# Where VectorE reads TensorE's convolution and output items within a step of the state-space scan

### Which function is being tuned?

```python
def _mamba(x, ...):                       # DI, DS, DC, DR = 256, 16, 4, 64
    xh, z = split(x @ in_proj.T)
    xc = silu(conv_b + sum(xp[:, k:k + Ls, :] * conv_w[:, k] for k in range(DC)))
    dt, Bm, Cm = split(xc @ x_proj.T)
    delta = softplus(dt @ dt_w.T + dt_b)
    # per channel d and state s, over time:
    #   h = h * exp(delta * A) + (delta * xc) * B ;  y = sum_s h * C
    y = (y + xc * Dsk) * silu(z)
    return y @ out_proj.T
h = x + mamba_f(x) + flip(mamba_b(flip(x)))
```

### What was edited?

VectorE's read of an X or O item goes behind the second half scan of its step; the other kinds stay between the halves. Instructions and waits are the same, only their order on VectorE differs.

```diff
-                if e and ENDS[e - 1] is not None:
-                    item_v(*ENDS[e - 1])
+                it = ENDS[e - 1] if e else None
+                behind = it is not None and it[0] in ("X", "O")
+                if it is not None and not behind:
+                    item_v(*it)
                 scan_chunk(e, 1)
+                if behind:
+                    item_v(*it)
                 if e == GATES_AT:
```

### What does the profiler show before the change?

One profiled execution on the slowest core, in us unless ns is written; L12 is line 12 of the kernel. 1 busy time (PEld: TensorE's weight loads), 2 busy tenths in 40 slices (PEclk: granted clock), 3 DMA queues, 4 the chain that ended last, 5 costly groups with the idle time before them and its releaser, 6 DMA issues.

```text
span 592.2 us, 9186 instructions
## 1 busy us (share of the span) xinstructions
PE 496.3 (84%) x3346; PEld 409.9 (69%) x3346; DVE 470.3 (79%) x707; ACT 438.9 (74%) x835; POOL 338.7 (57%) x161
## 2 busy tenths in 40 slices
PE   3578999939898999889987996798875678999997
PEld 2246867838785688777965676687764665898696
DVE  5866877899988886798889987989999998646422
ACT  2459888979988699999686799989787641752250
POOL 3104667768969688696895779777676671100000
PEclk9898999969998999899999997999899799956999
DMA  8030212212331221133121221222262122000101
GB/s 258 0 115 37 70 73 72 87 32 97 114 110 40 103 72 72 71 112 112 72 72 71 72 96 56 72 107 72 90 196 80 65 86 92 0 1 2 35 1 37
DMA packets 18237, 44.77 MB, mean 76 GB/s; under 512 B 1360, under 2 KB 7632, under 8 KB 17936
## 3 DMA queue, kind: packets, MB, share of 16 engines
q1 hardware_dynamic: 18192, 44.18, 22.0%
HBM read 42.61 MB, written 1.57 MB: 75 GB/s over the span
## 4 chain that ended last, share of the span: by engine, by line
PE 42%; ACT 24%; DVE 24%; issue 6%; POOL 2%; DMA 1%; POOLq 0%; DVEq 0%; ACTq 0%
ACT dBuT L636 11%; PE pro L1283 11%; PE yT L1283 9%; DVE area L1070 9%; PE yT L1287 9%; PE dBu L1287 7%; ACT dA L620 7%; PE dBu L1283 5%; DVE area L1067 3%; PE pro L1287 1%; DVE area L847 1%; POOL hc L534 1%; ACT area L598 1%; DVE pre L1032 1%; ACT th L586 1%
## 5 line engine op out<-in xcount | busy, mean ns | idle before, releaser
L534 POOL TENSOR_TENSOR hc<-area 128x1024 f32<-128x1024 f32 x127 | 301.5, 2376 | 136.5 <-DVE area L1067 79.9
L636 ACT ACTIVATE dBuT<-area,bT 128x256 f32<-128x256 f32 x492 | 208.0, 499 | 6.4 <-PE dBu L1287 6.3
L1287 PE MATMUL dBu<-ident,dBuT 128*128 128x128 f32 x992 | 141.2, 281 | 44.1 <-DVE area L1070 22.7
L1287 PEld LDWEIGHTS dBu<-ident,dBuT 128*128 128x128 f32 x992 | 114.3, 144 | 56.4 <-ACT dBuT L636 20.1
L620 ACT ACTIVATE dA<-area,Aneg 128x1024 f32<-128x1024 f32 x124 | 141.5, 1144 | 15.3 <-DVE area L1070 12.4
L1287 PE MATMUL yT<-ident,hc 128*128 128x128 f32 x1024 | 139.9, 282 | 2.5 <-POOL hc L534 2.2
L1287 PEld LDWEIGHTS yT<-ident,hc 128*128 128x128 f32 x1024 | 120.4, 145 | 21.4 <-issue 16.4
L1067 DVE TENSOR_TENSOR_SCAN area<-dA,area,dBu 128x512 f32<-128x512 f32 x62 | 79.2, 1277 | 5.7 <-PE dBu L1287 1.5
L1067 DVE TENSOR_TENSOR_SCAN area<-dA,dBu 128x512 f32<-128x512 f32 x62 | 74.7, 1205 | 11.2 <-PE dBu L1287 10.5
L1070 DVE TENSOR_TENSOR_SCAN area<-dA,area,dBu 128x512 f32<-128x512 f32 x62 | 79.2, 1278 | 4.4
L1070 DVE TENSOR_TENSOR_SCAN area<-dA,dBu 128x512 f32<-128x512 f32 x62 | 74.7, 1205 | 8.1 <-PE dBu L1287 7.6
(11 more groups left out here) (236 smaller groups left out, 604.2 us busy)
## 6 DMA issues: line engine op xcount, KB each, us to landing
area<-bc_rows SPq DMA_DIRECT2D x64, 512.0 KB, 3.6
dBuT<-w_in SPq DMA_DIRECT2D x1, 2048.0 KB, 9.0
wp<-wpack_in SPq DMA_DIRECT2D x1, 1030.0 KB, 7.7
x<-x_in SPq DMA_DIRECT2D x2, 512.0 KB, 6.7
hc<-bcast_in SPq DMA_DIRECT2D x1, 1024.0 KB, 10.8
Bb<-bc_rows SPq DMA_DIRECT2D x2, 512.0 KB, 3.9
out<-x SPq DMA_DIRECT2D x4, 256.0 KB, 2.4
bc_rows<-xdbl SPq DMA_DIRECT2D x4, 128.0 KB, 3.6
```

What stands on the lines that cost most here:

```text
L534: g_.tensor_tensor(hc[:, e % 3, :], hs[:, e % 3, :], Cb[:, g % 3, :], ALU.mult).then_inc(hc_done, 1)
L636: return nc.scalar.activation(dBuT[:, SCALED.index(g) % 2, n, :], duT[par][:, n, :], ACT.Copy, scale=bT[:, par, n, s:s + 1])
L1287: return nc.tensor.matmul(out, in_, ident[:, :] if idn is None else idn, start=start, stop=True, is_transpose=True, skip_group_check=True)
```

### How long did it take before?

| | before |
|---|---|
| median of two runs | 590.3 us |
| the profiled execution's own time, its span | 594.0 us, 592.2 us |
| PE, DVE, ACT, POOL busy | 84%, 79%, 74%, 57% of the span |
| granted TensorE clock, mean | 0.937 |
| chain that ended last | PE 42%, ACT 24%, DVE 24%, issue 6% |
| half scans at L1067, L1070 | mean 1277 ns (second half), 1205 ns (first half) |
| VectorE's read of an X item, L940 | 12 times, median 687 ns |
| idle time of VectorE ahead of L940 | 10.1 us, 6 times, until the tanh |
| TensorE's waits for L940 (weight loads) | 8.2 us, 6 times before L1283; 2.5 us, 2 times before L1287 |

### What did the forecast say?

TensorE was taken to set the pace in most steps, VectorE in a few. Five late items at 0.7 us gave 3.5 us, less a little given back: 590.3 + 3 = 593.5 us, with 586 to 600 us 8 times in 10.

### Faster or slower?

The kernel now needs 1.4% more time.

The kernel became slower: 597.29 us median over 11 runs (596.86 to 604.79) against 593.24 us over 10 runs of the kernel before (586.17 to 595.54). The ratio is 1.0143, with a 95% interval of 1.0088 to 1.0199, which is 8.4 us of 590. Executions of one and the same kernel differ by up to 9 us here, mostly along with the mean clock that TensorE was granted (in its executions with a clock on record the kernel before mostly took 585 to 589 us at 0.945 or more and 594 to 596 us at 0.937 to 0.940; a few took 592 us at 0.945 to 0.948), so the ratio with its interval is to be used and not the difference of the two medians. The profiled execution took 604.75 us with a span of 603.0.

The account below looks back on a forecast made before the run.

Parts of the forecast that it names:

- The direction: Whole kernel: slightly slower, 590.3 to 593.5 us; chances 0.92 within 2%, 0.06 slower and 0.02 faster by over 2%.
- the early reads: Items where VectorE idles 1.78 us until the tanh: the second half scan fits into the hole, TensorE sees nothing, 0 us.
- the five late reads: Two items beside added bias rows, three beside normalization: read 1.2 us later, about 0.7 us idle each, 3.5 us in all.
- the count of the late reads: Of 18 moved reads, five were counted as reached late by VectorE: two beside added bias rows, three beside normalization.
- about half the items: Group where VectorE comes early to the item: nothing gained and nothing lost by the move.
- The strongest way to the other side: TensorE pays the full half scan, 1.27 us, at all 18 items: 613 us; chance of over 2% slower 0.06.

### Why was the prediction wrong?

**What caused the loss.** VectorE did its instructions in the order in which the kernel issues them, and TensorE begins the next item in its one PSUM bank only after VectorE's read. The 18 moved reads, 12 of convolution items and 6 of output items, fall into two halves. At nine VectorE is early, or nobody waits for the read. At the nine others a gate product, an added bias row, normalization or the selection of the experts fills VectorE's time around the read, and the change puts a half scan of 1.2 us on the path from TensorE's last item to its next. With only these nine reads moved the kernel was 2.5% slower (ratio 1.0246, interval 1.0182 to 1.0310); with only the other nine moved nothing changed (1.0005, 0.9963 to 1.0047). In one trace of the changed kernel with TensorE's longest waits filled with repeated transposes, the clock behind these waits stayed up, and the order alone cost 6.35 us in the scans. The change took 8.4 us by the timed runs; what goes beyond 6.35 us stands beside differences of TensorE's clock, of which more below, and is only partly settled.

**The direction and the early reads were right.** The prediction said that where VectorE stood idle until the tanh the half scan fits into the hole and TensorE sees nothing. In unit one (a unit is the scan of one batch row in one direction, 32 steps) the second to fourth convolution items cost 0.00 us together, and VectorE's idle time before the convolution reads fell from 10.1 to 2.6 us without any gain.

**The price of the five late reads was right in the sum, not one by one.** The prediction took 0.7 us each, 3.5 us in all, for the two beside the added bias rows and the three beside normalization. With the clock equal on both sides they measured 1.16 + 1.08 + 1.11 = 3.35 us. The one behind the 4.2 us row of normalization cost 1.08 us by itself; there TensorE's wait for the read grew by nearly the whole half scan, from 2.87 to 4.05 us. The two after it cost 0.55 us each, the two beside the bias rows 0.58 us each. That the sum came out is in part luck. At the first of the two beside the bias rows VectorE was not late before the change, but idle for 0.69 us, less than the half scan:

```profile
187.34 0.69 DVE L940 SCALAR_TENSOR_TENSOR area<-th,pro 128x512 f32<-128x512 f32 x1 [0.69 <-ACT th L586]
```

**The step that failed is the count of the late reads.** The prediction put "about half the items" into the group that costs nothing and counted five late ones, which leaves about four of the 18 without a price. The dear ones among these are the first convolution items of units two and three: there VectorE carries the gate product of the unit before (1.23 us) between the first half scan and the read, so it is late as well, and TensorE already waited 1.04 us for the read before the change. The wait became 2.21 us. Nothing takes this back, as TensorE sets the pace in that step, where it starts a new sum with 16 more matmul instructions (1.95 us): 1.18 and 1.19 us, 2.4 us. The prediction also had no term for the two output items of unit four, 0.43 us together, at which VectorE is busy with the selection of the experts. With these and 0.2 us in unit one the sum would have been 6.35 us in place of its 3 us (and 590.3 + 3 is 593.3, not 593.5).

**The second miss is TensorE's clock.** The prediction had no term for it. In the profiled execution of the changed kernel, 604.75 us and one of its slowest, the granted clock was at the lower of its two levels behind the first convolution items of units one, two and three and behind the read after the long normalization. At the last of these places four matmuls took 3.78 us, against 1.99 us in the trace of before:

```profile
325.47 3.78 PE L1287 MATMUL pro<-hT,wtap 128*128 128x512 f32 x4 [4.05 <-DVE area L940]
```

Against the trace with the filled waits this cost 1.63 + 1.66 + 1.65 + 2.60 = 7.5 us in the scans, and 4.5 us came back behind the scans, where the same 609 matmuls ran at 0.90 instead of 0.86. What of this belongs to the change is only partly settled. Equal waits of 2.21 us were followed by a fall of the clock in one unit and not in the other of one trace; a wait of 2.88 us in the old order was followed by a fall, and the same wait of 2.87 us in the kernel before was not. With the first read of each unit put back in the old order the fall in unit one came all the same, and the one behind the long normalization came in all three other traces that had this read in the old order, where it cost 1.6 to 2.9 us. So a late read does not by itself decide it.

On the other hand, at five places in the eight traces (the three first items, the read beside the first bias row, the read behind the long normalization) the lower clock followed 12 of 16 moved reads whose waits were not filled, but only 6 of 20 reads in the old order. All six executions with the nine late reads moved had a mean clock of 0.940 or less, while 15 of the 17 runs of the kernel before beside them had 0.945 or more; and this kernel was 14.5 us slower where the order alone explains 6. At one and the same mean clock, too, the changed kernel took about 597 us (0.946) and the kernel before mostly 586 to 588 us (0.945 to 0.948), about 10 us apart. At the read beside the first bias row the clock was down in all four traces with this read moved, and in two of four with it in the old order; in those two the scans lost 2.2 us there. So a part of these 10 us may be such falls; no trace shows what it is. Filling TensorE's waits with repeated transposes kept the clock up at these places in one execution, and yet its four runs took 592.5 to 604 us. That longer waits make such falls likelier is therefore plausible, not shown.

**The strongest way to the other side** was all 18 reads paying 1.27 us, 613 us. The traces show nine that pay nothing and three that pay nearly all of it (1.18, 1.19 and 1.08 us at equal clock).

### What carries over to other kernels?

When an instruction that another engine waits for is put behind other work on an in-order queue, sort its instances by who is early: at one where the queue's engine idles until the data is there the move is free and gains nothing, and at one where it arrives late the move costs up to the whole duration of what was put ahead. Go through every instance, since one line stands for steps with different neighbours; here the reads beside rarer work (a gate product twice in a unit, an added bias row, a normalization row, the selection of the experts) made the loss of the order. Read such a loss place by place, by the distance between the same landmark in both traces, for a stretch at a lower clock elsewhere can hide or double it in the span, and look whether the trace of before has such stretches itself.

### What did the runs show of the hardware?

TensorE's granted clock fell behind waits of 1.90, 2.21 and 2.88 us, and did not fall behind waits of 1.90, 2.21 and 2.87 us elsewhere; such a fall cost 1.6 to 2.9 us in the steps where TensorE sets the pace. Executions of one kernel differed by 8 to 12 us, mostly along with the mean granted clock (the changed kernel: 597.1 us at 0.946 and 604.8 us at 0.935), about as much as the change under study.
